# One head fewer between the score matmuls and the attention-value matmuls of a local-attention loop

## The chip, the cores and the metric

The kernel runs on all 8 cores of one Trainium2 chip. Each core handles 4 of the 32 sequences on its own; the cores exchange nothing. The metric is the device time in microseconds (us) of the slowest core, lower is better. TensorE is called PE here, VectorE DVE, ScalarE ACT, GpSimd POOL and SyncE SP, as the profile calls them. PEld is PE's weight load.

## The reference

One transformer layer, cut to what matters here. Attention is local (a band of 128 tokens to each side) with token 0 global, so that a block of 128 queries sees its own block of keys, the one before, the one after, and key block 0.

```python
# x: [32, 2048, 1024], 16 heads of 64
def attn(x):                                   # on layernorm(x)
    q, k, v = proj(Wq), proj(Wk), proj(Wv)     # each [b, head, s, 64]
    scores = einsum('bnsd,bntd->bnst', q, k) * 64 ** -0.5
    mask = |i - j| <= 128, row 0 and column 0 all True
    a = softmax(where(mask, scores, -inf))
    return einsum(einsum('bnst,bntd->bnsd', a, v) as [b, s, 1024], Wo)
x = x + layernorm(attn(layernorm(x)))
x = x + layernorm(ffn(layernorm(x)))           # gated, ternary weights, int8 activations
```

## The kernel before, in words

The program is written by hand for each engine: one walk over the same Python code per engine role emits that engine's instructions, and waits and increments on named semaphores tie the engines together. There is no scheduler. The order in which the Python code calls its helpers is the order of every engine's queue. On DVE and ACT each instruction also waits for the end of the one before it (the class `ChainEng`, whose line 71 is therefore the line that the profile gives for every operation of these two engines).

There are three stages. First the four attention weights are transposed (until some 200 us). Then `phase_A` does the attention for 4 sequences, together with the preparation of the feed-forward weights in small units (`run_prep_units`). Then `phase_B` does the feed-forward part. The change is in `phase_A` alone.

`phase_A` goes over 16 groups (4 sequences times 4 groups of 4 token tiles). For a group it projects Q, K and V (lines 515 to 609) and then runs `a2_heads` for the blocks of 128 queries whose keys are ready, 16 blocks per sequence. After each call come the epilogue of the block before (`a2_epi`), the input statistics of one tile of the next group (`a1_stage0123`) and three preparation units. In 15 of the 16 blocks of a sequence a head needs four key tiles (`nt == 4`); block 0 needs all 16 and takes the other branch. So the branch of the change runs 60 times on a core, each time over 16 heads.

The parts of a head h in that branch, with names used below:

- S(h): four matmuls of line 665 into the PSUM pool PC or PD, in turn. PE waits first for ePA, ePE and ePF (projections, long done) and then for the eviction of the pool, two heads earlier.
- E(h): one ACT exponential, 128x512, from PC or PD into slot h mod 4 of `Asb`. It waits for S(h) and for the attention-value matmuls that last read the slot, four heads earlier.
- M(h): one DVE multiply by the mask, in place on the slot. It waits for E(h) and increments `vMask`.
- A(h): four matmuls of line 704 into the pool PE or PF, in turn (these are PSUM pools; they share their names with nothing on the engines). PE waits for `vMask` of head h, then for the eviction of the pool, two heads earlier.
- O(h): a DVE reciprocal of the row sum (column 64) and a DVE multiply into `AO`, which frees the pool.

`scores_part` emits S, E and M; `av_part` emits A and O. Before the change, `pend` is a list that lets two heads wait: A(h-2) is issued after S(h). After the 16 heads PE transposes `AO` (line 805), DVE casts it to `AOT`, and PE multiplies by Wo (line 832). On ACT, the epilogue of the block before (it begins with the activation into `proj`) stands behind the 16 exponentials of the present block; on DVE its part (`ysb`) stands behind the two casts to `AOT`.

Of the kernel before, what the change touches and what calls it, by code (L numbers as in the profile page):

```python
# [91 lines left out]
class Walk:  # L92
# [533 lines left out]
    def a2_heads(self, s_, qb):  # L626
# [65 lines left out]
        def av_part(hh, ghead, aslots):  # L692
            pool = "PE" if (self.t["avgrp"] % 2 == 0) else "PF"
            self.tick("avgrp")
            kf = self.tick("f" + pool)
            self.slot_user[aslots[0]] = (pool, kf)
            if self.R == "t":
                self.w("vMask", self.caps[("vm", ghead)])
                self.pfill(pool, kf)
                last = None  # L700
                for ki in range(nt):
                    kb = kbs[ki]
                    acol = 512 * aslots[0] + 128 * ki
                    last = self.e.matmul(  # L704
                        h.psum[pool][:, 0:65],
                        h.Asb[:, acol:acol + 128],
                        h.Vt[:, 1040 * kb + 65 * hh:1040 * kb + 65 * (hh + 1)],
                        start=(ki == 0), stop=(ki == nt - 1))
                self.inc(last, "f" + pool, 1)
            ke = self.tick("e" + pool)  # L710
            if self.R == "v":
                self.w("f" + pool, kf)
                v = self.e
                v.reciprocal(st[:, 8:9], h.psum[pool][:, 64:65])
                i = v.tensor_scalar(h.AO[:, 64 * hh:64 * (hh + 1)],
                                    h.psum[pool][:, 0:64], st[:, 8:9], None,
                                    ALU.mult)
                self.inc(i, "e" + pool, 1)

        def av16_a(hh, ghead):  # L720
            pool = "PE" if (self.t["avgrp"] % 2 == 0) else "PF"
            self.tick("avgrp")
            kf = self.tick("f" + pool)
            ka = self.tick("tAVa")
            self.slot_user[0] = ("AVa", ka)
            self.slot_user[1] = ("AVa", ka)
            if self.R == "t":
                self.w("vMask", self.caps[("vm01", ghead)])
                self.pfill(pool, kf)
                last = None  # L730
                for ki in range(8):
                    kb = kbs[ki]
                    last = self.e.matmul(
                        h.psum[pool][:, 0:65],
                        h.Asb[:, 128 * ki:128 * (ki + 1)],
                        h.Vt[:, 1040 * kb + 65 * hh:1040 * kb + 65 * (hh + 1)],
                        start=(ki == 0), stop=False)
                self.inc(last, "tAVa", 1)
            return pool, kf

        def av16_b(hh, ghead, pool, kf):
            for ii in (2, 3):
                self.slot_user[ii] = (pool, kf)
            if self.R == "t":
                self.w("vMask", self.caps[("vm23", ghead)])
                last = None
                for ki in range(8, 16):
                    kb = kbs[ki]
                    last = self.e.matmul(
                        h.psum[pool][:, 0:65],  # L750
                        h.Asb[:, 128 * ki:128 * (ki + 1)],
                        h.Vt[:, 1040 * kb + 65 * hh:1040 * kb + 65 * (hh + 1)],
                        start=False, stop=(ki == 15))
                self.inc(last, "f" + pool, 1)
            ke = self.tick("e" + pool)
            if self.R == "v":
                self.w("f" + pool, kf)
                v = self.e
                v.reciprocal(st[:, 8:9], h.psum[pool][:, 64:65])
                i = v.tensor_scalar(h.AO[:, 64 * hh:64 * (hh + 1)],  # L760
                                    h.psum[pool][:, 0:64], st[:, 8:9], None,
                                    ALU.mult)
                self.inc(i, "e" + pool, 1)

        if nt == 4:
            pend = []
            for hh in range(NH):
                ghead = self.tick("ghead")
                aslots = scores_part(hh, ghead, [0])
                self.caps[("vm", ghead)] = self.t["vMask"]  # L770
                if len(pend) == 2:
                    av_part(*pend.pop(0))
                pend.append((hh, ghead, aslots))
            for p in pend:
                av_part(*p)
        else:
            pend = None
            for hh in range(NH):
                ghead = self.tick("ghead")
                if pend is not None:  # L780
                    ph, pg = pend
                    pp, pkf = av16_a(ph, pg)
                scores_part(hh, ghead, [0, 1])
                self.caps[("vm01", ghead)] = self.t["vMask"]
                if pend is not None:
                    av16_b(ph, pg, pp, pkf)
                scores_part(hh, ghead, [2, 3])
                self.caps[("vm23", ghead)] = self.t["vMask"]
                pend = (hh, ghead)
            ph, pg = pend  # L790
            pp, pkf = av16_a(ph, pg)
            av16_b(ph, pg, pp, pkf)
# [821 lines left out]
```

How the kernel before makes its waits and increments, by code:

```python
    def _settle_and_wait(self):  # L77
        wk, p = self.wk, self.pend
        if p is None:
            return
        rec = wk._edge_of.get(id(p))
        if rec is not None and rec[0] is p:
            edge = rec[1:]
        else:
            self.cnt += 1
            p.then_inc(wk.h.sems[self.ser], 1)
            edge = (self.ser, self.cnt)
            wk._edge_of[id(p)] = (p, self.ser, self.cnt)
        self.raw.wait_ge(wk.h.sems[edge[0]], edge[1])
# [20 lines left out]
    def inc(self, instr, sem, n=1):  # L110
        assert instr is not getattr(self, "_last", None), f"double inc {sem}"
        instr.then_inc(self.h.sems[sem], n)
        self._last = instr
        if n == 1:
            self._edge_of[id(instr)] = (instr, sem, self.t[sem])
        else:
            self._edge_of[id(instr)] = (instr, sem, -1)
        return instr
# [1 line left out]
    def w(self, sem, val):  # L120
        if val > 0:
            self.e.wait_ge(self.h.sems[sem], val)
# [40 lines left out]
            def gq(instr):  # L163
                _k[0] += 1
                instr.then_inc(h.sems["gser"], 1)
                g.wait_ge(h.sems["gser"], _k[0])
```

## Time and profile before

| what | value |
|---|---|
| median of 2 runs | 8312.34 us (8291.08 to 8333.61) |
| profiled execution, its own time | 8184.24 us |
| span of its slowest core | 8182.4 us |
| spans of the 8 cores | 8151.2 to 8182.4 us |
| mean granted PE clock of the cores | 0.765 to 0.768 of full speed |
| PE busy | 67% of the span |
| DVE busy | 46% |
| ACT busy | 30% |

The span runs from a core's first instruction to its last; 1.8 us of the execution's own time lie around it. In the page's forty slices the first 18 or so are the weight transposes and the attention, where PE's clock is mostly at 0.5 to 0.7 in the mean of a slice; the last 22 are the feed-forward part at 0.8. Busy shares of the whole span say little about a stage, so the stage of the change has to be read by itself.

### The profile page before, as it was taken

Reading aid. Unit: us, or ns where it says so; the run is one execution under the profiler, and the core shown is the slowest. Engines: PE = TensorE matmul, PEld = TensorE weight load, DVE = VectorE, ACT = ScalarE, POOL = GpSimd, SP = SyncE. Lnnn points to the kernel's source line nnn. Section 1 sums busy time; section 2 is a strip of 40 time slices with the busy share of each in tenths; the row PEclk is TensorE's granted clock in tenths of the full one; section 3 lists DMA queues with packets and bytes.
Section 4 is the critical chain, followed back from the end, with each engine's and each line's share of the span. In section 5 each row is a group of like instructions: output and inputs, shape, how many; then the busy total and the mean of one; then the engine's idle time right before and its main releaser. Section 6 shows DMA issues by size and latency. Waiting matters only on the chain.

```text
span 8182.4 us, 120317 instructions; the slowest of 8 cores (8151.2 to 8182.4 us)
## 1 busy us (share of the span) xinstructions
PE 5487.5 (67%) x34578; PEld 2958.7 (36%) x34578; DVE 3723.0 (46%) x8559; ACT 2489.1 (30%) x3778; POOL 92.8 (1%) x184
## 2 busy tenths in 40 slices
PE   3666666667666766663667676767677676767676
PEld 2334444434344444342233333333333333333333
DVE  4555545565655455563343333334343434343433
ACT  0223513333333423252232323232323222232323
POOL 1000000000000000000000000000000000000000
PEclk9766576666676676655888888888888888888888
DMA  3111111121111111116322221212121212222221
GB/s 101 42 52 41 37 38 43 44 54 38 47 43 40 36 36 36 50 53 173 126 75 78 69 87 61 95 53 96 55 93 60 88 65 83 70 78 78 72 85 53
DMA packets 450183, 536.23 MB, mean 66 GB/s; under 512 B 112672, under 2 KB 374816, under 8 KB 448544
## 3 DMA queue, kind: packets, MB, share of 16 engines
q1 hardware_dynamic: 407552, 427.86, 17.1%
q0 software_dynamic: 18432, 33.56, 2.6%
q10 hardware_dynamic: 23584, 67.12, 2.1%
q8 instruction: 324, 5.31, 0.3%
q14 instruction: 291, 2.38, 0.1%
HBM read 486.54 MB, written 75.50 MB: 69 GB/s over the span
## 4 chain that ended last, share of the span: by engine, by line
PE 33%; DVE 10%; ACT 6%; issue 3%; DVEq 1%; another core or an unknown queue 0%; ACTq 0%; DMA 0%; SPq 0%
PE PA L1375 10%; PE PE L1164 6%; PE PF L1172 5%; DVE statsC L71 5%; PE PB L1164 5%; PE PB L1172 5%; ACT uh L71 3%; DVE junkV L71 2%; ACT d_sb L71 1%; DVE out_sb L71 1%; ACT hqT L71 1%; PE PC L1289 1%; PE PD L1289 1%; ACT statsC L71 1%; DVE Hb L71 1%
## 5 line engine op out<-in xcount | busy, mean ns | idle before, releaser
L1375 PE MATMUL PA<-wd_sb,hqT 128*128 128x512 bf16 x4096 | 1063.7, 412 | 0.0
L1289 PE MATMUL PC<-I,uh 128*128 128x128 f16 x1024 | 111.5, 239 | 1004.1 <-ACT hqT L71 925.3
L71 ACT ACTIVATE Asb<-PC,cm 128x512 bf16<-128x512 f32 x608 | 417.9, 687 | 723.7 <-PE PC L665 693.8
L1375 PEld LDWEIGHTS PA<-wd_sb,hqT 128*128 128x128 bf16 x4096 | 415.9, 105 | 466.8 <-issue 129.3
L71 DVE SCALAR_TENSOR_TENSOR junkV<-d_sb 128x1024 bf16<-128x1024 bf16 x64 | 78.4, 1225 | 1085.1 <-ACT d_sb L71 1085.1
L71 ACT ACTIVATE Asb<-PD,cm 128x512 bf16<-128x512 f32 x608 | 417.8, 687 | 435.8 <-PE PD L665 389.2
L1164 PE MATMUL PE<-wgsl,xqT 128*128 128x512 bf16 x2048 | 521.9, 401 | 34.3 <-DMA wd_sb<-wdTd 32.7
L1172 PE MATMUL PF<-wu_sb,xqT 128*128 128x512 bf16 x2048 | 487.4, 381 | 0.0
L1172 PE MATMUL PB<-wu_sb,xqT 128*128 128x512 bf16 x2048 | 483.8, 379 | 0.0
L1164 PE MATMUL PB<-wgsl,xqT 128*128 128x512 bf16 x2048 | 483.8, 379 | 0.0
L71 DVE SCALAR_TENSOR_TENSOR Hb<-gs_sb,statsC,PF 128x512 bf16<-128x512 bf16 x256 | 191.4, 748 | 616.3 <-PE PF L1172 446.4
L1289 PEld LDWEIGHTS PC<-I,uh 128*128 128x128 f16 x1024 | 79.0, 105 | 1066.1 <-issue 1028.3
L71 DVE SCALAR_TENSOR_TENSOR Hb<-gs_sb,statsC,PB 128x512 bf16<-128x512 bf16 x256 | 191.4, 748 | 591.9 <-PE PB L1172 408.4
L665 PE MATMUL PC<-QTr,KT 64*128 64x128 bf16 x2432 | 337.1, 285 | 133.8 <-ACT wtst L71 57.6
L71 DVE TENSOR_TENSOR Asb<-Asb,M_MID 128x512 bf16<-128x512 bf16 x832 | 353.9, 425 | 125.9 <-ACT Asb L71 41.9
L704 PE MATMUL PE<-Vt,Asb 128*128 128x65 bf16 x1920 | 181.7, 235 | 332.2 <-DVE Asb L71 232.7
L665 PE MATMUL PD<-QTr,KT 64*128 64x128 bf16 x2432 | 344.3, 290 | 57.5 <-ACT Asb L71 11.5
L71 ACT ACTIVATE gs_sb<-PE,czero,statsC 128x512 bf16<-128x512 f32 x256 | 199.0, 777 | 583.6 <-PE PE L1164 513.7
L71 ACT ACTIVATE gs_sb<-PB,czero,statsC 128x512 bf16<-128x512 f32 x256 | 199.0, 777 | 583.3 <-PE PB L1164 497.6
L71 DVE TENSOR_REDUCE hpart<-Hb 128x1 f32<-128x512 bf16 x512 | 351.2, 686 | 53.1
L546 PE MATMUL PE<-xhT,wqT 128*128 128x128 bf16 x2048 | 179.8, 268 | 249.7 <-DVE xhT L71 249.7
L71 ACT ACT_TABLE_LOAD x66 | 84.7, 1283 | 783.1 <-DVE statsC L71 348.7
(187 smaller groups left out, 8267.6 us busy)
## 6 DMA issues: line engine op xcount, KB each, us to landing
wgsl<-wgTd SPq DMA_DIRECT2D x256, 1024.0 KB, 5.3
wld<-wg SPq DMA_DIRECT2D x64, 512.0 KB, 4.0
wld<-wu SPq DMA_DIRECT2D x64, 512.0 KB, 3.9
wld<-wd SPq DMA_DIRECT2D x64, 512.0 KB, 4.4
y<-out_sb ACTq DMA_DIRECT2D x64, 512.0 KB, 2.7
xt<-x POOLq DMA_DIRECT2D x64, 256.0 KB, 4.8
xr<-x POOLq DMA_DIRECT2D x64, 256.0 KB, 4.2
x1d<-x1sl ACTq DMA_DIRECT2D x64, 256.0 KB, 2.0
```

The source lines that it names most:

```text
L71: instr = real(*a, **k)
L546: last = self.e.matmul(h.psum[pool][:, 128 * oc4:128 * (oc4 + 1)], h.wqT[:, H * kc + 128 * oc: H * kc + 128 * (oc + 1)], h.xhT4[:, 512 * k ...
L665: last = self.e.matmul(h.psum[pool][:, 128 * j:128 * (j + 1)], kslice, qslice, start=True, stop=True)
L704: last = self.e.matmul(h.psum[pool][:, 0:65], h.Asb[:, acol:acol + 128], h.Vt[:, 1040 * kb + 65 * hh:1040 * kb + 65 * (hh + 1)], start=(ki ...
L1164: last = self.e.matmul(self.ppsum(gp), h.xqT[i][:, 128 * kc:128 * (kc + 1)], h.wgsl[(kwg - 1) % 2][:, 512 * kc:512 * (kc + 1)], start=(kc ...
L1172: last = self.e.matmul(self.ppsum(up), h.xqT[i][:, 128 * kc:128 * (kc + 1)], h.wu_sb[:, INNER * kc + 512 * icb: INNER * kc + 512 * (icb + 1)],
L1289: last = self.e.matmul(ps[:, 128 * j:128 * (j + 1)], h.uh[:, 128 * icj:128 * (icj + 1)], h.I16[:], start=True, stop=True)
L1375: last = self.e.matmul(h.psum[pooldown][:, 512 * half:512 * (half + 1)], h.hqT[sl2][:, 128 * j:128 * (j + 1)], h.wd_sb[:, 1024 * icj + 512 ...
```

## The change: the list of two becomes one pending head

A(h-1), not A(h-2), is issued after S(h), and O moves with it. No instruction is added or removed on any engine, and no size, buffer or tile changes. DMA issues stay where they are, since none stands inside the loop over heads.

```diff
         if nt == 4:
-            pend = []
+            pend = None
             for hh in range(NH):
                 ghead = self.tick("ghead")
                 aslots = scores_part(hh, ghead, [0])
                 self.caps[("vm", ghead)] = self.t["vMask"]
-                if len(pend) == 2:
-                    av_part(*pend.pop(0))
-                pend.append((hh, ghead, aslots))
-            for p in pend:
-                av_part(*p)
+                if pend is not None:
+                    av_part(*pend)
+                pend = (hh, ghead, aslots)
+            av_part(*pend)
```

PE's queue at the start of the first block of heads, before. Line 665 is S, line 704 is A.

```order
L665 MATMUL PC<-QTr,KT 128x128 x4
L665 MATMUL PD<-QTr,KT 128x128 x4
L665 MATMUL PC<-QTr,KT 128x128 x4
L704 MATMUL PE<-Vt,Asb 128x65 x4
L665 MATMUL PD<-QTr,KT 128x128 x4
L704 MATMUL PF<-Vt,Asb 128x65 x4
L665 MATMUL PC<-QTr,KT 128x128 x4
L704 MATMUL PE<-Vt,Asb 128x65 x4
```

The same place after the change:

```order
L665 MATMUL PC<-QTr,KT 128x128 x4
L665 MATMUL PD<-QTr,KT 128x128 x4
L704 MATMUL PE<-Vt,Asb 128x65 x4
L665 MATMUL PC<-QTr,KT 128x128 x4
L704 MATMUL PF<-Vt,Asb 128x65 x4
L665 MATMUL PD<-QTr,KT 128x128 x4
L704 MATMUL PE<-Vt,Asb 128x65 x4
L665 MATMUL PC<-QTr,KT 128x128 x4
```

S(2) stood ahead of A(0) and now stands behind it; from there on the two still alternate, but each A is one head younger.

DVE's queue at the end of that block, before: the last mask, then O(13), O(14) and O(15), then the casts.

```order
L71 TENSOR_TENSOR Asb<-Asb,M_QB1 128x512
L71 RECIPROCAL statsB0<-PF 128x1
L71 TENSOR_SCALAR AO<-PF,statsB0 128x64
L71 RECIPROCAL statsB0<-PE 128x1
L71 TENSOR_SCALAR AO<-PE,statsB0 128x64
L71 RECIPROCAL statsB0<-PF 128x1
L71 TENSOR_SCALAR AO<-PF,statsB0 128x64
L71 CAST AOT<-PC 128x512
L71 CAST AOT<-PD 128x512
```

The same place after the change:

```order
L71 TENSOR_TENSOR Asb<-Asb,M_QB1 128x512
L71 RECIPROCAL statsB0<-PE 128x1
L71 TENSOR_SCALAR AO<-PE,statsB0 128x64
L71 RECIPROCAL statsB0<-PF 128x1
L71 TENSOR_SCALAR AO<-PF,statsB0 128x64
L71 CAST AOT<-PC 128x512
L71 CAST AOT<-PD 128x512
```

Only O(14) and O(15) are left behind the last mask; O(0) has moved forward, between M(1) and M(2).

## Rows read from the trace of the kernel before

**Rows 1.** Windows: stage, width, busy and count of PE, PEld, DVE, ACT, POOL; clock, DMA, GB/s.
```profile
228.85:3679.96 3451.11, 2319.81 (x18504) 1434.09 (x18504) 1904.99 (x4730) 1191.72 (x2084) 63.38 (x118) 0.67 0.17 43
3935.00:8182.40 4247.40, 2998.27 (x14773) 1400.62 (x14771) 1629.27 (x3526) 1241.37 (x1592) 0.00 (x0) 0.85 0.24 75
```

**Rows 2.** Windows: 60 head loops, first M start to last O end: one, and the sum.
```profile
3555.97:3575.64 19.67, 13.44 (x116) 8.38 (x116) 14.04 (x48) 11.58 (x18) 0.00 (x0) 0.50 0.09 28
...
sum 1182.37, PE 807.68 PEld 502.32 DVE 842.15 ACT 693.29 POOL 0.00; mean PE 13.46 PEld 8.37 DVE 14.04 ACT 11.55 POOL 0.00
```

**Rows 3.** Timeline (start us, us, engine, line), middle of one block's heads.
```profile
1500.66 0.38 PE L704 MATMUL PF<-Vt,Asb 128*128 128x65 bf16 x4
...
1501.11 0.58 PE L665 MATMUL PC<-QTr,KT 64*128 64x128 bf16 x4
...
1501.42 0.28 DVE L71 TENSOR_SCALAR AO<-PE,statsB 128x64 bf16<-128x64 f32 x1
1501.81 0.43 DVE L71 TENSOR_TENSOR Asb<-Asb,M_MID 128x512 bf16<-128x512 bf16 x1
...
1501.85 0.38 PE L704 MATMUL PE<-Vt,Asb 128*128 128x65 bf16 x4 [0.16 <-DVE AO L71]
1501.90 0.69 ACT L71 ACTIVATE Asb<-PC,cm 128x512 bf16<-128x512 f32 x1 [0.42 <-PE PC L665]
...
1502.34 0.58 PE L665 MATMUL PD<-QTr,KT 64*128 64x128 bf16 x4
...
1503.00 0.42 DVE L71 TENSOR_TENSOR Asb<-Asb,M_MID 128x512 bf16<-128x512 bf16 x1
```

**Rows 4.** Timeline, start of the same block's heads, from M(0).
```profile
1494.10 1.48 DVE L71 TENSOR_TENSOR Asb<-Asb,M_MID 128x512 bf16<-128x512 bf16 x3
...
1494.78 0.38 PE L704 MATMUL PE<-Vt,Asb 128*128 128x65 bf16 x4 [6.02 <-DVE Asb L71]
...
1495.39 0.58 PE L665 MATMUL PD<-QTr,KT 64*128 64x128 bf16 x4 [0.23 <-issue]
...
1495.91 0.40 PE L704 MATMUL PF<-Vt,Asb 128*128 128x65 bf16 x4
...
1496.18 0.69 ACT L71 ACTIVATE Asb<-PD,cm 128x512 bf16<-128x512 f32 x1 [6.38 <-PE PD L665]
...
1496.24 0.61 PE L665 MATMUL PC<-QTr,KT 64*128 64x128 bf16 x4
...
1497.04 0.43 DVE L71 TENSOR_TENSOR Asb<-Asb,M_MID 128x512 bf16<-128x512 bf16 x1 [0.80 <-ACT Asb L71]
```

**Rows 5.** Timeline, end of the same block's heads, to the epilogue of the block before.
```profile
1511.23 1.11 ACT L71 ACTIVATE proj<-PA,czero 128x1024 bf16<-128x1024 f32 x1
1511.49 0.42 DVE L71 TENSOR_TENSOR Asb<-Asb,M_MID 128x512 bf16<-128x512 bf16 x1
...
1513.34 0.17 DVE L71 RECIPROCAL statsB<-PF 128x1 f32<-128x1 f32 x1
...
1513.62 0.28 DVE L71 TENSOR_SCALAR AO<-PF,statsB 128x64 bf16<-128x64 f32 x1
...
1514.16 0.58 PE L805 MATMUL PC<-Ib,AO 128*128 128x128 bf16 x4 [1.05 <-DVE AO L71]
...
1514.98 0.69 DVE L71 CAST AOT<-PC 128x512 bf16<-128x512 f32 x1 [1.08 <-PE PC L805]
...
1515.70 0.20 ACT L71 ACTIVATE statsB<-statsB 128x1 f32<-128x1 f32 x1
...
1516.58 0.55 DVE L71 TENSOR_SCALAR ysb<-proj,statsB 128x1024 bf16<-128x1024 bf16 x1
```

**Rows 6.** Timeline, the epilogue's hand-over behind a block 0.
```profile
1024.51 0.20 ACT L71 ACTIVATE statsB<-statsB 128x1 f32<-128x1 f32 x1
...
1025.03 0.55 DVE L71 TENSOR_SCALAR ysb<-proj,statsB 128x1024 bf16<-128x1024 bf16 x1 [0.34 <-ACT statsB L71]
```

**Rows 7.** Timeline, S(0) and E(0) of the block of rows 3 to 5.
```profile
1486.91 0.38 PE L665 MATMUL PC<-QTr,KT 64*128 64x128 bf16 x4 [0.59 <-ACT wtst L71]
...
1487.55 0.69 ACT L71 ACTIVATE Asb<-PC,cm 128x512 bf16<-128x512 f32 x1
```

## The prediction, made before the changed kernel ran

> **What bounds the kernel now.** I first asked for the windows of the stages, because shares of the whole span mix the attention with a feed-forward part that the change doesn't touch. The attention stage takes 3451 us of the 8182, with a mean clock of 0.67, and the feed-forward 4247 us at 0.85 [rows 1]. No engine is full in the attention stage; DVE, at 1905 of 3451 us, is only 55% busy. So within it a chain of waits sets the time, and it has to be read from the timeline.
>
> Next the windows of the loops over 16 heads in the branch that changes, each from the start of M(0) to the end of O(15). The 60 of them last 1182.37 us together, 19.71 us each; in one of them DVE is busy for 14.04 us, PE for 13.44, ACT for 11.58, and the granted clock is 0.50, which is 1.2 GHz [rows 2].
>
> The timeline in the middle of such a loop shows who leads. One M starts at 1501.81 and the next at 1503.00, 1.19 us later [rows 3]. Between them lie a mask of 0.43, a reciprocal of 0.17 and a multiply of 0.28 (their durations in [rows 3, 5]), which make 0.88, and three hand-overs of 0.10 between chained operations; together that is 1.18. DVE has no wait for another engine in there: the mask of 1501.81 begins 0.11 after the O before it. PE, on the other hand, waits: the A of 1501.85 starts 0.15 after the O that ended at 1501.70 [rows 3]. So DVE's chained work of 1.19 us a head is the bound, and PE and ACT follow. Twelve to thirteen heads go at that pace; at the loop's start three masks are done in one go and DVE then idles 0.80 for E(3) [rows 4].
>
> **The change, part by part.** Nothing is added or taken away, so DVE's 1.19 a head stays as a floor. What the change moves is a dependence. PE takes its queue in order, and S(h+2) now stands directly behind A(h), where S(h+3) stood before. A(h) needs M(h). Hence a loop closes over two heads instead of three: M(h), A(h), S(h+2), E(h+2), M(h+2). Its links, each from a row:
>
> - M start to A start, where A had been waiting for it: 1494.10 to 1494.78, 0.68 us [rows 4]. That is the 0.43 of the first of the three masks and 0.25 of hand-over.
> - A start to the next S start, where A had waited: 1500.66 to 1501.11 and 1501.85 to 1502.34, 0.45 and 0.49; I take their mean, 0.47 [rows 3]. It is 0.61 in one place behind a long wait and 0.33 where PE never waited (1495.39 to 1495.91 is S, and 1495.91 to 1496.24 the A in question) [rows 4].
> - S start to E start: 1501.11 to 1501.90, 0.79 [rows 3].
> - E itself: 0.69 [rows 3].
> - E end to M start, with DVE waiting: 1496.87 to 1497.04, 0.17 [rows 4].
>
> The sum is 0.68 + 0.47 + 0.79 + 0.69 + 0.17 = 2.80 us for two heads, 1.40 a head, against DVE's 1.19. Before, the same 2.80 was spread over three heads, 0.93 a head, and lay beside DVE's work. That cover is what goes away.
>
> Now one whole loop, with M(0) at 0. The even heads follow the chain: M(2) at 2.80, M(14) at 7 x 2.80 = 19.60. The odd heads have the same chain but start early (M(1) follows M(0) at once), so they come as soon as DVE is through with M and O of the even head: M(15) at 19.60 + 1.19 = 20.79. Then A(15) 0.68 later. From A's start to the reciprocal has no row with DVE waiting; the transposes of line 805 take 0.82 from start to the cast, with PE busy for 0.58, where A is busy for 0.38 [rows 5, 3], so I take 0.82 - 0.20 = 0.62. The bounds are 0.38 (no hand-over) and 0.82; that is +-0.2 us a loop, 12 us in all. The last reciprocal and multiply take 1513.34 to 1513.90, 0.56 [rows 5]. O(15) ends at 20.79 + 0.68 + 0.62 + 0.56 = 22.65. Only two O stand behind the last mask now, and this count holds that gain. The loop grows by 22.65 - 19.71 = 2.94 us, and 60 of them by 176 us.
>
> The other move is on ACT. The epilogue of the block before begins behind E(15). In the block shown `proj` starts 2.67 us before O(15) ends, and the last small activation ends at 1515.90, 0.68 before DVE's `ysb` [rows 5]; where DVE waits for it directly, the hand-over is 0.32 [rows 6]. So 0.36 us is free. After the change S(15) starts 0.46 before M(14) (M(13) is at -1.61, A(13) at -0.93), E(15) ends 1.02 after M(14), and O(15) ends 3.05 after it. `proj` thus starts 1.94 before O(15) ends, 0.73 later than now, and `ysb` is late by 0.73 - 0.36 = 0.37 in that block. I take 0.3 for all, since the free part varies, and 56 blocks (the first of a sequence has no epilogue pending): 17 us. The bounds are 0 and 0.4 x 56 = 22.
>
> Nothing between the loops changes order. The waits there (preparation loads, the transposes, the projections) start behind the loops and so don't hide them; all 193 us fall on the path. The clock costs nothing: it is 0.50 in these loops already [rows 2].
>
> Sum: 176 + 17 = 193 us on the profiled execution's 8184.2 (span 8182.4 and 1.8 around it), so 8377, or 2.36%. The median of the runs shown is 8312, 1.6% above the profiled one; 2.36% of it gives 8508. I forecast 8508.
>
> **Rules of the skill against the rows.** The two sentences' worth that follow can be left out. In these loops DVE is the busiest engine by occupancy (14.04 of 19.67 us) [rows 2], and the Trainium skill, "Perfetto Trace Analysis", section Identifying the Most-Contended Engine, says to judge the bound by the engine with the highest occupancy; nothing is added to DVE, so by that rule alone the time stays at 8312, which is the second rival below. A start to S start is 0.45 to 0.49 where PE had waited [rows 3], while the skill's "TensorE: Matmul & The Clock Gate", section Step-by-step: what each phase is for, has PE pull weight loads ahead of running matmuls, with the matmuls themselves in program order; if that hid the link as well as where PE didn't wait, it would be 0.33 and the sum lower by 7 x 0.14 x 60 = 59 us.
>
> **Rivals.** About 2% is what a measurement of this kernel tells from no change; that is 164 us here, and the forecast passes it if the loop is longer than 2.73 us, so the margin is thin.
>
> Partly hidden: if A starts 0.58 after M (0.43 and the 0.15 hand-over of [rows 3]) and S follows A by 0.33, the loop is 2.56, a block's loop 7 x 2.56 + 1.19 + 1.76 = 20.87, and the whole 60 x 1.16 + 17 = 87 us: 8401, 1.1% slower. Against it: A waits for two things in turn, the mask and then its pool, and the row that shows just that order has 0.68.
>
> Not slower: the new order is hidden behind DVE's 1.19 a head. The loop must then be 2.38 or less. The place is the link from A to E. At 2.4 GHz S to E takes 0.64, 1486.91 to 1487.55 [rows 7], and with the two shorter links above this gives 2.41, almost there. O(15) would end at 2.41 + 13 x 1.19 + 1.76 = 19.64, or 0.07 less than now, with 0 to 4 us of gain: 8308 to 8312. It decides from a clock of 2.4 GHz in the loops. Against it: the clock there is 0.50 and PE would be less busy, not more.
>
> More than counted: if S follows A by 0.61 each time, as in [rows 4], the loop is 2.94, 7 x 0.14 x 60 = 59 us more: 252 us, 8568. Against it: the 0.61 stands behind a wait of 6.02 us, and the new waits will be near 1 us.
>
> **How the numbers follow.** The forecast 0.66, partly hidden 0.14, not slower 0.10, more than counted 0.10. A tenth of the forecast's own share falls under 2%. So slower by over 2% is 0.60 + 0.10 = 0.70, faster by over 2% is 0.03 (out of the third case, for a mechanism that I don't see), and within 2% is 0.27. The runs of the kernel before lie from 8184 to 8334, and 193 more is 8377 to 8527; with the bounds of the small terms the range is 8370 to 8560, which leaves out the not-slower case and the end of the last one.
>
> **What would show it.** In the new trace M(h) to M(h+2) should be 2.8 us in mid-loop, alternating 1.19 and 1.6; the wait in front of every second M should be for ACT's `Asb`, some 0.4 us; A should wait for DVE's `Asb` and not for `AO`; the loops should last 22.6 us; and the `ysb` multiply should show a wait for ACT's `statsB`. The feed-forward stage should be as long as before. The forecast is wrong if masks still come every 1.19 us, or if the stretches between the loops get shorter by as much as the loops grow.

## The result and the profile after

The changed kernel is slower: 8472.62 us median of 11 runs against 8281.09 of 10, ratio 1.0283 with a 95% interval of 1.0216 to 1.035. In some executions the cores of one die show a lower granted clock and take longer; this ratio and most of those below leave such executions out, while the two medians, which hold them, would give 1.023. The profiled execution of the changed kernel has a span of 8407.7 us on its slowest core, against 8182.4. The forecast was 8508 us and 2.36%.

First the stages, as windows (width, then busy time and count of PE, PEld, DVE, ACT, POOL, then clock, DMA share and GB/s). The first row of each goes from the first M of the attention to its last O, the second from there to the end. The changed kernel:

```profile
224.64:3874.97 3650.33, 2299.63 (x18370) 1427.87 (x18508) 1904.26 (x4730) 1192.04 (x2085) 63.50 (x118) 0.66 0.16 41
3874.97:8407.70 4532.73, 3080.35 (x15101) 1471.69 (x15390) 1711.93 (x3668) 1291.77 (x1683) 0.00 (x0) 0.82 0.26 81
```

The kernel before, for the second stretch (the first is in [rows 1]):

```profile
3679.96:8182.40 4502.44, 3083.23 (x15390) 1464.30 (x15390) 1712.70 (x3669) 1292.03 (x1683) 0.00 (x0) 0.83 0.26 81
```

The attention stage grew by 3650.3 - 3451.1 = 199 us. DVE is busy for 1904 us in it, 1905 before, so for DVE all of the growth is waiting. The other 26 us of the span lie outside (30 more behind the attention, 4 less ahead of it); I come back to them.

Next the 60 head loops, as windows from M(0) to the end of O(15). Here are the window of one of them and the sum over all 60:

```profile
1557.48:1580.45 22.97, 14.12 (x120) 8.74 (x120) 14.03 (x48) 11.56 (x17) 0.00 (x0) 0.50 0.01 2
...
sum 1372.43, PE 844.42 PEld 522.23 DVE 841.83 ACT 684.63 POOL 0.00; mean PE 14.07 PEld 8.70 DVE 14.03 ACT 11.41 POOL 0.00
```

Against [rows 2] the sum is 1372.4 - 1182.4 = 190 us longer, 22.87 us a loop instead of 19.71. DVE's busy time in one is 14.03, against 14.04. The clock is 0.50, as it was. So 190 of the 199 us are in the loops.

The timeline in the middle of that loop (start us, us, engine, line) answers to [rows 3]:

```profile
1566.12 0.43 DVE L71 TENSOR_TENSOR Asb<-Asb,M_MID 128x512 bf16<-128x512 bf16 x1 [0.58 <-ACT Asb L71]
...
1566.80 0.38 PE L704 MATMUL PE<-Vt,Asb 128*128 128x65 bf16 x4 [0.64 <-DVE Asb L71]
...
1567.28 0.58 PE L665 MATMUL PC<-QTr,KT 64*128 64x128 bf16 x4
1567.31 0.43 DVE L71 TENSOR_TENSOR Asb<-Asb,M_MID 128x512 bf16<-128x512 bf16 x1
...
1568.07 0.69 ACT L71 ACTIVATE Asb<-PC,cm 128x512 bf16<-128x512 f32 x1 [1.01 <-PE PC L665]
...
1568.92 0.43 DVE L71 TENSOR_TENSOR Asb<-Asb,M_MID 128x512 bf16<-128x512 bf16 x1 [0.53 <-ACT Asb L71]
```

Read it as a loop: the M of an even head at 1566.12, its A at 1566.80 (0.68 later), the S of the next even head at 1567.28 (0.48), its E at 1568.07 (0.79) and ending at 1568.76 (0.69), its M at 1568.92 (0.16 behind that end). That is 2.80 us. The M of the odd head in between, at 1567.31, is 1.19 after the first. A now waits for DVE's `Asb`, where before it waited for `AO`; and M waits for ACT, where before it had no wait.

In this loop the odd masks come 1.19 us behind the even ones to the end. In most of the others they fall behind and wait for ACT too. These are M(14) and M(15) of another loop, 1.60 us apart:

```profile
1431.58 0.43 DVE L71 TENSOR_TENSOR Asb<-Asb,M_MID 128x512 bf16<-128x512 bf16 x1
...
1433.18 0.42 DVE L71 TENSOR_TENSOR Asb<-Asb,M_MID 128x512 bf16<-128x512 bf16 x1 [0.52 <-ACT Asb L71]
```

The end of the first block's heads (M(0) at 1557.48) answers to [rows 5] (`proj` and the last line belong to the epilogue of the block before):

```profile
1578.41 1.11 ACT L71 ACTIVATE proj<-PA,czero 128x1024 bf16<-128x1024 f32 x1
1578.66 0.43 DVE L71 TENSOR_TENSOR Asb<-Asb,M_MID 128x512 bf16<-128x512 bf16 x1
...
1579.34 0.38 PE L704 MATMUL PF<-Vt,Asb 128*128 128x65 bf16 x4 [0.81 <-DVE Asb L71]
...
1579.90 0.17 DVE L71 RECIPROCAL statsB<-PF 128x1 f32<-128x1 f32 x1
1580.17 0.28 DVE L71 TENSOR_SCALAR AO<-PF,statsB 128x64 bf16<-128x64 f32 x1
...
1582.88 0.20 ACT L71 ACTIVATE statsB<-statsB 128x1 f32<-128x1 f32 x1
...
1583.40 0.55 DVE L71 TENSOR_SCALAR ysb<-proj,statsB 128x1024 bf16<-128x1024 bf16 x1 [0.38 <-ACT statsB L71]
```

`proj` now starts 2.04 us before the last O ends (1580.45), not 2.67, and `ysb` starts 2.95 behind it, not 2.68, with a wait for ACT that it did not have. Over the whole run the `ysb` line in the view of groups by line shows the same, before and then after:

```profile
L71 DVE TENSOR_SCALAR ysb<-proj,statsB 128x1024 bf16<-128x1024 bf16 x64 | 35.0, 546 | 14.4 <-ACT statsB L71 7.5 <-DVE AOT L71 0.6 <-DVE sabs L71 0.2
```

```profile
L71 DVE TENSOR_SCALAR ysb<-proj,statsB 128x1024 bf16<-128x1024 bf16 x64 | 34.9, 546 | 33.0 <-ACT statsB L71 30.2 <-DVE AOT L71 2.4
```

### The profile page after: what moved, and what is told of

It is laid out like the page before. It is cut to its first block, busy times and chain, and to the rows that moved or that the text cites. A ratio compares the mean times of both kernels' runs of the same rounds, so it can differ in the third digit from the quotient of the medians.

```text
span 8407.7 us, 119885 instructions; the slowest of 8 cores (8344.5 to 8407.7 us)
## 1 busy us (share of the span) xinstructions
PE 5460.1 (65%) x34146; PEld 2956.0 (35%) x34578; DVE 3721.5 (44%) x8559; ACT 2488.5 (30%) x3778; POOL 92.9 (1%) x184
## 4 chain that ended last, share of the span: by engine, by line
PE 32%; DVE 10%; ACT 6%; issue 3%; DVEq 1%; another core or an unknown queue 0%; ACTq 0%; DMA 0%; SPq 0%
PE PA L1374 10%; PE PE L1163 6%; PE PF L1171 5%; DVE statsC L71 5%; PE PB L1171 5%; PE PB L1163 5%; ACT uh L71 3%; DVE junkV L71 2%; ACT hqT L71 1%; ACT d_sb L71 1%; DVE out_sb L71 1%; DVE xqT L71 1%; PE PD L1288 1%; ACT statsC L71 1%; DVE Hb L71 1%
## 5 line engine op out<-in xcount | busy, mean ns | idle before, releaser
L704 PEld LDWEIGHTS PE<-Vt,Asb 128*128 128x128 bf16 x1920 | 117.6, 117 | 640.6 <-issue 640.6
```

The lines of the kernel that those rows point to most:

```text
L704: last = self.e.matmul(h.psum[pool][:, 0:65], h.Asb[:, acol:acol + 128], h.Vt[:, 1040 * kb + 65 * hh:1040 * kb + 65 * (hh + 1)], start=(ki ...
```

## The experiments

The theory: A(h) with S(h+2) behind it in PE's queue closes a loop over two heads, M, A, S, E, and its 2.80 us, 1.40 a head, replace DVE's 1.19 a head. The rivals: DVE's new order (O one head younger) is what costs; PE's order costs by itself, whatever waits stand in it; an engine's busy time is the bound in the changed kernel too. In all runs the 60 head loops are measured in the trace as above, since they scatter far less than whole runs: in the changed kernel's trace they last 22.83 to 22.89 us on all eight cores, though the cores' spans lie up to 63 us apart. The granted clock in them is 0.50 to 0.51 in every run.

### Which queue's order costs

e1_pe_order keeps the changed order on PE and puts DVE's back. `av_part` is split into its matmuls and its O:

```diff
-                if pend is not None:
-                    av_part(*pend)
+                if opend:
+                    o_part(*opend.pop(0))
+                if pend is not None:
+                    opend.append(av_part(*pend))
                 pend = (hh, ghead, aslots)
-            av_part(*pend)
+            opend.append(av_part(*pend))
+            for o in opend:
+                o_part(*o)
```

> PE's queue as in the changed kernel (A(h-1) behind S(h)), DVE's queue as before (O(h-2) behind M(h)). Theory, two-head loop plus the pool: A(h) needs the pool that O(h-2) frees, and O(h-2) now stands behind M(h), so the link from M to A grows from 0.68 to 0.43 + 0.10 + 0.17 + 0.11 + 0.28 + 0.15 = 1.24 us, and the loop over two heads from 2.8 to about 3.36. Head loops of about 27 us against 19.7 before and 22.9 in the changed kernel, the whole about 8281 + 440 = 8720, ratio 1.05. Rival, PE's order alone sets the cost and the pool wait is hidden: head loops of about 23.4 us, ratio 1.03. Second rival, the cost of the change came from DVE's order: ratio 1.00.

Measured: ratio 1.0497 [1.037, 1.0624]. The windows over its 60 head loops give 26.8 us each, 27 expected:

```profile
sum 1608.02, PE 844.87 PEld 522.92 DVE 841.68 ACT 715.85 POOL 0.00; mean PE 14.08 PEld 8.72 DVE 14.03 ACT 11.93 POOL 0.00
```

Its timeline shows the longer link:

```profile
1700.68 0.42 DVE L71 TENSOR_TENSOR Asb<-Asb,M_MID 128x512 bf16<-128x512 bf16 x1 [1.81 <-ACT Asb L71]
...
1701.92 0.38 PE L704 MATMUL PE<-Vt,Asb 128*128 128x65 bf16 x4 [1.43 <-DVE AO L71]
...
1704.01 0.42 DVE L71 TENSOR_TENSOR Asb<-Asb,M_MID 128x512 bf16<-128x512 bf16 x1 [1.05 <-ACT Asb L71]
```

M to A is 1.24 us, because A also waits for the O that frees its pool and that O stands behind the M again; M to the next M but one is 3.33. The longer link counts in full.

e2_dve_order does the reverse: DVE's queue as in the changed kernel, PE's as before.

```diff
                 if pend is not None:
-                    av_part(*pend)
+                    rec = av_alloc(*pend)
+                    o_part(*rec)
+                    mmq.append(rec)
+                    if len(mmq) == 2:
+                        av_mm(*mmq.pop(0))
                 pend = (hh, ghead, aslots)
```

> DVE's queue as in the changed kernel (O(h-1) behind M(h)), PE's queue as before (A(h-2) behind S(h)). Theory, the loss is the loop M(h), A(h), S(h+2): it isn't closed here, S(h+3) follows A(h) as before, so masks come every 1.19 us and the head loops last 19.3 to 19.7 us, the whole 0.997 to 1.001 of before. Rival, DVE waits for younger attention-value matmuls and that is the loss: head loops near 22.9 us and a ratio near 1.03.

Measured: ratio 0.9938 [0.9881, 0.9996], head loops of 19.37 us:

```profile
sum 1162.25, PE 811.04 PEld 503.20 DVE 841.86 ACT 687.15 POOL 0.00; mean PE 13.52 PEld 8.39 DVE 14.03 ACT 11.45 POOL 0.00
```

With the same DVE queue as the changed kernel nothing is lost; 0.3 us a loop is even won, since only two O stand behind the last M. The rival of DVE's order falls: it is PE's order that makes the loop.

### Shortening the links

e3_swap is the changed kernel with PE's two waits in front of A exchanged:

```diff
-                self.w("vMask", self.caps[("vm", ghead)])
                 self.pfill(pool, kf)
+                self.w("vMask", self.caps[("vm", ghead)])
```

> The changed kernel with PE's two waits in front of A swapped: pool first, mask last. Theory, the loop through M start to A start sets the time and the second wait costs 0.11 us in it: M start to A start falls from 0.68 to 0.57, head loops from 22.87 to about 22.0 us, the whole by 50 us, ratio to before about 1.022. Rival, DVE's or ACT's busy time with its hand-overs sets the loop: head loops stay at 22.9, ratio 1.028.

Measured: head loops of 22.03 us, 22.0 expected; the whole has a ratio of 1.0133 [1.0013, 1.0254], an interval that holds the 1.022 expected but doesn't test it.

```profile
sum 1321.84, PE 843.66 PEld 522.27 DVE 841.26 ACT 681.69 POOL 0.00; mean PE 14.06 PEld 8.70 DVE 14.02 ACT 11.36 POOL 0.00
```

A wait that is met already, but stands behind the one that is not, costs 0.11 us each time it is on the path (M to A falls from 0.68 to 0.57): 0.84 us a loop for not a single instruction of work.

e5_trim_after also leaves out waits that are met long before, three of PE in front of S and one of ACT in front of E:

```diff
-                    self.w("ePA", self.caps[("a1epa", need_tile)])
-                    self.w("ePE", kgc[0])
-                    self.w("ePF", kgc[1])
+                    if hh == 0 or nt != 4:
+                        self.w("ePA", self.caps[("a1epa", need_tile)])
+                        self.w("ePE", kgc[0])
+                        self.w("ePF", kgc[1])
...
-                    if prev:
+                    if prev and (nt != 4 or hh < 4):
```

> As e3_swap, and three waits of PE in front of S are left out from the second head on (they are long met), and ACT's wait for the slot from the fifth head on (PE's order already covers it). No instruction of work changes. Theory, each link counts in full: A to S falls from 0.47 to about 0.33, S to E from 0.79 to about 0.7, the loop over two heads to 2.45, head loops to about 20.2 us, ratio about 1.01. Rival, met waits are free on PE (the link is the restart after an idle stretch): as e3_swap, loops of 22.0 us.

Measured: head loops of 20.70 us, where 20.2 were expected, and a ratio of 1.0118 [1.0029, 1.0208]. Its timeline (line 705 is A, 666 is S in this kernel):

```profile
1602.02 0.42 DVE L71 TENSOR_TENSOR Asb<-Asb,M_MID 128x512 bf16<-128x512 bf16 x1 [0.22 <-ACT Asb L71]
...
1602.59 0.38 PE L705 MATMUL PE<-Vt,Asb 128*128 128x65 bf16 x4 [0.39 <-DVE Asb L71]
...
1602.90 0.60 PE L666 MATMUL PC<-QTr,KT 64*128 64x128 bf16 x4
...
1603.65 0.69 ACT L71 ACTIVATE Asb<-PC,cm 128x512 bf16<-128x512 f32 x1 [0.61 <-PE PC L666]
...
1604.51 0.42 DVE L71 TENSOR_TENSOR Asb<-Asb,M_MID 128x512 bf16<-128x512 bf16 x1 [0.21 <-ACT Asb L71]
```

The links are 0.57, 0.31, 0.75, 0.69 and 0.17, 2.49 us in all (2.45 expected; the wait on ACT gave 0.04, not 0.09). So A to S falls to what [rows 4] showed where PE never waited (0.33), and the remaining 2.49 is still over twice DVE's 1.19: at one pending head these trims don't hide the loop. 2.2 of the changed kernel's 3.2 us a loop are gone all the same.

b1_trim_before puts PE's trims (the exchange and the three waits) into the kernel before.

> The kernel before with PE's waits in front of A swapped and the three long-met waits in front of S left out from the second head on, the same trims that shorten the changed kernel's loop. Theory: before, the links lie under DVE's 1.19 us a head, so the masks still come every 1.19 us; only the first wait of a head loop (0.80 us for E(3)) gets shorter by some 0.2. Head loops 19.5 us, ratio 0.995 to 1.00. Rival, the links are on the path before too: head loops 18.5 us or less, ratio 0.99 or less.

Measured: ratio 1.001 [0.9975, 1.0045], head loops of 19.51 us:

```profile
sum 1170.68, PE 778.81 PEld 500.07 DVE 842.03 ACT 694.66 POOL 0.00; mean PE 12.98 PEld 8.33 DVE 14.03 ACT 11.58 POOL 0.00
```

These trims take 0.25 us out of the links, which over some seven and a half turns should be 1.9 us a loop in the changed kernel; with two heads pending they are worth 0.2. They lie under DVE's work there.

### Cutting the work instead

If the changed kernel waits for a loop of links, less work on DVE must not help it; the kernel before, bound by DVE, must gain. f1_pair (on the kernel before) lets the A of an even and an odd head write one pool side by side and does O once for the two. The wait for the pool in front of the odd head's A goes with that, but b1_trim_before has shown that waits like it are worth little here.

```diff
+            if not odd:
+                return
-                v.reciprocal(st[:, 8:9], h.psum[pool][:, 64:65])
-                i = v.tensor_scalar(h.AO[:, 64 * hh:64 * (hh + 1)],
-                                    h.psum[pool][:, 0:64], st[:, 8:9], None,
-                                    ALU.mult)
+                pr = h.psum[pool][:, 0:130].rearrange("p (t c) -> p t c", c=65)
+                v.reciprocal(st[:, 8:10], pr[:, :, 64])
+                i = v.tensor_tensor(
+                    h.AO[:, 64 * (hh - 1):64 * (hh + 1)].rearrange(
+                        "p (t c) -> p t c", c=64),
+                    pr[:, :, 0:64],
+                    st[:, 8:10].unsqueeze(2).to_broadcast([128, 2, 64]),
+                    ALU.mult)
```

> The kernel before with O done once for two heads: A of an even and an odd head go to one PSUM pool side by side, then one reciprocal of 128x2 and one multiply of 128x2x64. Theory, DVE's chained 1.19 us a head is the bound with two heads pending: it falls to (2 x 0.53 + 0.27 + 0.43) / 2 = 0.88 us, PE's S and A back to back take 0.87, ACT 0.79. Head loops about 15.5 us, 250 us less in all, ratio 0.97. Rival, the three-head loop or PE holds them: head loops of 18 us or more, ratio 0.99.

Measured: ratio 0.9764 [0.9687, 0.9841], head loops of 16.65 us. That is 3.1 us less than before, but not the 15.5 that were expected. With DVE's work at 0.88 us a head by that expectation, the 2.80 of the links over three heads, an estimate of 0.93 a head, are no longer below it; f3_pair_trim, further down, tests this.

```profile
sum 999.26, PE 778.05 PEld 500.25 DVE 630.53 ACT 649.10 POOL 0.00; mean PE 12.97 PEld 8.34 DVE 10.51 ACT 10.82 POOL 0.00
```

f2_pair_mask adds the shorter mask: the key blocks are ordered `[qb - 1, qb + 1, 0, qb]`, with the mask sections to match, and

```diff
-                    a = h.Asb[:, 512 * asl:512 * (asl + 1)]
-                    i = self.e.tensor_tensor(a, a, h.maskbuf[masks[grp]][:],
-                                             ALU.mult)
+                    mw = 384 if nt == 4 else 512
+                    a = h.Asb[:, 512 * asl:512 * asl + mw]
+                    i = self.e.tensor_tensor(
+                        a, a, h.maskbuf[masks[grp]][:, 0:mw], ALU.mult)
```

> As f1_pair, and the key tile whose mask is all ones is put last, so that M takes 384 of 512 columns. M falls from 0.43 to about 0.36 us, DVE to 0.81 us a head, below PE's 0.87. Theory: PE or ACT now sets the pace, head loops 15 us, ratio 0.965, little better than f1_pair. Rival, DVE still sets it: 1 us less than f1_pair in each head loop, ratio 0.96.

Measured: ratio 0.9788 [0.9718, 0.9857], no better than f1_pair, though its head loops are at 16.11 us. Neither expectation was met: the loops gained 0.5 us each, 33 us in all, and the whole nothing, since the stretches between the loops came out 39 us longer in its profiled execution. The trace shows where: 36 of the 39 us are in the twelve stretches of 70 to 95 us that hold the projections of Q, K and V, which do the same work at a lower granted clock, 0.80 in the mean against 0.84. One of them, in f1_pair and then in f2_pair_mask:

```profile
3015.95:3098.24 82.29, 56.39 (x484) 36.29 (x484) 32.27 (x46) 7.22 (x17) 1.06 (x2) 0.87 0.12 30
3005.86:3099.29 93.43, 68.17 (x484) 42.94 (x484) 32.27 (x46) 7.28 (x17) 1.06 (x2) 0.73 0.11 26
```

All eight cores of that execution have a mean clock of 0.761 to 0.765, those of f1_pair's 0.770 to 0.774. Another execution of f2_pair_mask, at a clock of 0.769 to 0.773, took 8001.37 us, 8 less than f1_pair's lowest of 8009.41 and not 33. Whether the shorter mask has a part in the lower clock isn't shown.

g1_pair_one is the decisive one: both cuts on the changed kernel.

> The changed kernel (one head pending) with both of these cuts of DVE's work. Theory, its two-head loop has only M of DVE in it: it is 2.80 - 0.07 = 2.73 us, head loops about 22.2 us against 22.9, although DVE's work falls by over a quarter; ratio to before 1.02. Rival, the changed kernel is bound by DVE as well: head loops near 19 us or less, ratio 1.00 or less.

Measured: ratio 1.0184 [1.011, 1.0258], head loops of 21.98 us:

```profile
sum 1318.65, PE 839.95 PEld 522.17 DVE 566.28 ACT 677.61 POOL 0.00; mean PE 14.00 PEld 8.70 DVE 9.44 ACT 11.29 POOL 0.00
```

DVE has a third less to do than in the changed kernel (9.44 us a loop for 14.03), and the loop shrinks by 0.9 us of 22.9. Part of that is a link and not DVE's load: the mask itself lies in the loop, and M to the next M but one falls from 2.80 to 2.70 in the median. With two heads pending the pairing alone, a smaller cut, gives 3.1 us. The head loops of the changed kernel aren't bound by DVE's work.

### One head more, and a version that beats both

b3_three is the kernel before with `len(pend) == 3`.

> The kernel before with three heads pending instead of two (A(h-3) behind S(h)). Theory, with two pending DVE's 1.19 us a head is the bound already, so a third gives nothing in mid-loop; only the 0.80 us for which DVE waits for E(3) at the start of each head loop goes. Head loops of 19.0 us against 19.7, ratio 0.995. Rival, the loop over S, E, M and A still costs something with two pending: head loops of 18 us or less, ratio 0.985. Second rival, the four slots of Asb now bind E: head loops above 20 us.

There is no ratio for this run: its times lie from 8158 to 8365 us, those of the kernel before, taken beside it, from 8174 to 8488. Its head loops last 19.27 us (19.0 expected), so the third head gives 0.4 us a loop: two were nearly enough.

```profile
sum 1156.45, PE 782.41 PEld 485.18 DVE 841.55 ACT 694.58 POOL 0.00; mean PE 13.04 PEld 8.09 DVE 14.03 ACT 11.58 POOL 0.00
```

f3_pair_trim is f1_pair with PE's trims.

> f1_pair with the trimmed waits of PE. In f1_pair the head loops last 16.65 us, and A waits for the mask again about five times in one. Theory, with DVE's work cut, the loop over three heads is near the bound, so the trims (0.11 + 0.14 us of it) count again: head loops of 15.8 us, ratio 0.973 against 0.976. Rival, DVE's cut work or PE is the bound: head loops unchanged at 16.6.

Measured: head loops of 15.69 us (15.8 expected; 1 us less than f1_pair, where the same trims gave 0.2 in b1_trim_before). With DVE relieved, the links count again. Its ratio, 0.9553 [0.9397, 0.9709], was taken beside the same scattered times of the kernel before and carries no reading here.

f4_pair_three has three heads pending as well.

> f3_pair_trim with three heads pending. Theory, a further head of cover removes what is left of the loop, and PE's 0.87 us a head or DVE's 0.88 sets the pace: head loops of 15.0 us, ratio 0.965 to 0.97. Rival, the cover is complete with two: as f3_pair_trim.

Measured: head loops of 15.51 us, not 15.0; ratio 0.9476 [0.9395, 0.9557], beside the same scattered times. Its timeline at the start of a block's heads names what comes next, line 710 being A; the first row is A(1), the second E(4):

```profile
1410.70 0.40 PE L710 MATMUL PE<-Vt,Asb 128*128 128x65 bf16 x4
...
1411.26 0.69 ACT L71 ACTIVATE Asb<-PC,cm 128x512 bf16<-128x512 f32 x1 [6.48 <-PE PE L710]
```

E(4) needs the slot of head 0, and waits for the A of head 1: since the pairing, PE reports a pool full, and so its slots free, only with the odd head's A. With three heads pending that A stands behind the S of the new even head. In the trace each E of an even head from 4 to 14 waits so, some 0.45 us in all but E(4), 359 times in 360. It is not the four slots by themselves: b3_three has as many slots and as many heads pending, without the pairing, and there no E waits for A at all. A release of the slot with each head's own A, or a fifth slot, wasn't tried. Since the ratio was far from what the loops explain, the same kernel ran once more:

> The kernel of f4_pair_three once more, with more rounds beside the kernel before, since the times of both scattered in its first session. Theory: its head loops save 4.2 us each, 60 x 4.2 = 252 us of 8180, ratio 0.969. Rival, the 0.948 of the first session is real and there is a gain outside the head loops: ratio below 0.96.

Measured: 7966.73 us median against 8237.43, ratio 0.9676 [0.9628, 0.9724]. The 4.2 us that each loop saves, 252 us, give 0.969, within the interval, so no gain outside the head loops is needed. The 0.948 came from the kernel before, whose times beside it were one of 8174.31 us and six of 8322 to 8488; against the first, f4_pair_three's lowest of 7930.31 gives 0.970. This version is 3% faster than the kernel before and 6% faster than the changed one by their ratios (0.968 and 1.028), though nearly all of that is the pairing and the trims: the third head gives 0.2 us a loop of the 4.2.

## Why the prediction was right

The forecast of a slower kernel, by the mechanism it named, holds; 8472.62 us lies in the range of 8370 to 8560. That it lies only 35 us from 8508 is partly luck: the forecast was made on a median of 8312 us for the kernel before, from two runs, where ten give 8281, and the ratio came out at 1.028, not 1.024. Point by point:

- **The loop of 2.80 us.** Measured 2.80 in the row above, link by link: 0.68, 0.48, 0.79, 0.69, 0.16, for 0.68, 0.47, 0.79, 0.69, 0.17. The alternation of 1.19 and 1.6 is there at the start of the heads. e1 and e3 move one link each, e5 three, and the loop follows each time; e2 opens it and the loss is gone.
- **The head loops.** 22.87 us, not 22.65: 190 us instead of 176. The even heads were right: M(0) to M(14) takes 19.67 us in the mean over the 60 loops, for 19.60. From A(15) to the reciprocal it takes 0.57, not 0.62. The step that was too short is the one from M(14) to M(15), set at DVE's 1.19 us: it takes 1.40 in the mean, 0.21 more. The odd heads don't stay tied to the even ones. From M(2) to M(3) it is still 1.20, and the distance grows from pair to pair, since from there on a turn of the odd heads takes 2.83 to 2.86 us in the mean and one of the even heads 2.80 to 2.83; in 36 of the 60 loops M(15) waits for its own E (M(14) and M(15) in the second block of rows above). What makes the odd chain the slower one is open.
- **The epilogue of the block before.** Its shift was forecast as 17 us. From the last O to `ysb` there are 3.07 us in the mean over the 60 places where one is pending, 2.73 before, 20 us in all. Between the loops the time grew by only 9 us, so about half of the 20 doesn't reach the end, which the forecast had not allowed for; where it goes isn't shown.
- **Outside the loops nothing would move.** In the attention, that holds: 190 + 9 = 199 us against 193 in the forecast. But the profiled execution has 26 us more outside of it, most behind the attention, in the feed-forward part, whose code is the same. This goes with the run and not with the change: the same stretch took 4494.7 us in e2_dve_order and 4507.9 in e1_pe_order, where the clock was 0.83, and 4616.7 in e5_trim_after, where it was 0.80, though e1's attention stage is the slowest of all.
- **The rivals.** Not slower: it asked for a clock of 2.4 GHz in the loops, and the clock stayed at 0.50, 1.2 GHz. The rule that the busiest engine is the bound (the Trainium skill, "Perfetto Trace Analysis", Identifying the Most-Contended Engine) would have given no change; the trace disagrees, since DVE's 14.03 us a loop stayed as they were and the loop grew by 3.2. g1_pair_one shows that DVE can lose a third of its work there for 0.9 us of 22.9. Partly hidden: it asked for shorter links; these are real, 0.57 and 0.31, but only after the trims of e5_trim_after, not in the changed kernel. The loops of that run last 20.70 us, for the 20.87 that this rival gave. More than counted: over the 840 places where an S follows an A in the changed head loops, the link has a median of 0.44 us, a mean of 0.46, and is above 0.58 in 47.

The chance of slower by over 2% was 0.70, because the loop had to be over 2.73 us for it. That margin was as thin as said; the attention grew by 2.4%, and the ratio's interval starts at 1.0216. In the profiled executions the rest is the 26 us outside the attention; that it is the same in the other executions isn't shown.

## What to carry to other kernels

In a kernel like this, where each engine takes its queue in order, the number of items left pending between two stages decides how many items a dependence loop spans. Write the loop down link by link from the trace, hand-overs included, divide by the items it spans, and compare it with the busiest engine's chained work per item: above it the loop is the time, and cutting that engine's work gives little (g1_pair_one); well below it the links are nearly free and only work counts (b1_trim_before); near it both count (f1_pair and f3_pair_trim). Before making either change, see which side you are on. With one item more pending than the division asks for, look at when each buffer is given back, and not only at how many there are (f4_pair_three).

## What the runs showed of the hardware that I had not expected

A wait that is already met is not free when it stands in a chain that something waits for. On PE the pool's wait behind the mask's costs 0.11 us (M to A of 0.68 and 0.57), and three met waits in front of S cost 0.13 in all (A to S has a median of 0.44 in the changed kernel and 0.31 in e5_trim_after); on ACT one met wait costs 0.03 to 0.04 (S to E of 0.79 and 0.75 in the rows). The order of two waits alone was worth 50 us, 60 x 0.84, in the head loops of the changed kernel. In the kernel before, the same trims of PE gave 0.2 us a loop.

A multiply on DVE of 128x2x64 from PSUM, with the two factors broadcast, takes 0.29 us, hardly more than the 0.28 of the 128x64 one with a scalar for each partition. The trace of f1_pair has:

```profile
1509.34 0.17 DVE L71 RECIPROCAL statsB<-PE 128x2 f32<-128x2 f32 x1
...
1509.62 0.29 DVE L71 TENSOR_TENSOR AO<-PE,statsB 128x128 bf16<-128x128 f32 x1
```

The reciprocal takes 0.17 us for two columns as for one. So in these two sizes the time hardly depends on the columns, which is why pairing saves half of O: DVE's busy time in a head loop falls from 14.03 to 10.51 us.
